# Two graph layers on one core: layer 0 scored by whole F32 products in place of products of high and low parts

### Which function is being tuned?

```python
def _L0_gnn_ref(x, adjacency_mask, Wq, Wk, Wv, Wo, bo):
    q = split_heads(x @ Wq)
    k = split_heads(x @ Wk)
    v = split_heads(x @ Wv)
    sim = jnp.einsum('bhid,bhjd->bhij', q, k) * scale
    sim = jnp.where(adjacency_mask[:, None, :, :], sim, neg)
    attn = jax.nn.softmax(sim, axis=-1)
    out = jnp.einsum('bhij,bhjd->bhid', attn, v)
    return out.transpose(0, 2, 1, 3).reshape(...) @ Wo + bo
...
h = jnp.maximum(_layernorm(x, axis=-1), 0.0)
x = x + _L0_gnn_ref(h, adj, ...)
h = jnp.maximum(_layernorm(x, axis=-1), 0.0)
x = x + _L1_gnn_ref(h, adj, ...)      # cosines, second attention, adjacency product, relu
```

### Which lines change?

Queries and keys of layer 0 are copied whole out of PSUM (by VectorE in the first slots, else by ScalarE, which before copied them to the staging buffer), and are no longer split. A step's two heads are scored by one F32 product each, in place of the four F32R products high-high, high-low, low-high and low-low. GpSimd's two operations for each q0 and k0 part, and their places in the staging buffer, are gone. Scores now wait for the copy out of PSUM.

```diff
-SPLIT_BY_DVE = ("h0_turn", "q0", "k0", "fold")
-SPLIT_TASKS = ("h0_turn", "q0", "k0", "h1_turn", "q1", "k1", "n_turn")
+SPLIT_BY_DVE = ("h0_turn", "fold")
+SPLIT_TASKS = ("h0_turn", "h1_turn", "q1", "k1", "n_turn")
+
+WHOLE_TASKS = ("q0", "k0")
...
-        q0_parts, k0_parts = sb("q0_parts", [P, DC, 2, tokens], F32R), sb("k0_parts", [P, DC, 2, tokens], F32R)
+        q0, k0 = sb("q0_sb", [P, DC, tokens]), sb("k0_sb", [P, DC, tokens])
...
                     if u.tile == 0:
-                        wait_parted(pe, "q0", u.graph, u.chunk)
-                        wait_parted(pe, "k0", u.graph, u.chunk)
-                    for n, (a, b) in enumerate(((0, 0), (0, 1), (1, 0), (1, 1))):
-                        for v, dst in zip(pair, banks):
-                            rows = slice(D0 * v.j, D0 * v.j + D0)
-                            made = nc.tensor.matmul(dst[:, :], q0_parts[rows, u.chunk, a, q], k0_parts[rows, u.chunk, b, :],
-                                                    start=n == 0, stop=n == 3)
-                            if n == 3:
-                                made.then_inc(scores_ready, 1)
+                        wait_out(pe, "q0", u.graph, u.chunk)
+                        wait_out(pe, "k0", u.graph, u.chunk)
+                    for v, dst in zip(pair, banks):
+                        rows = slice(D0 * v.j, D0 * v.j + D0)
+                        nc.tensor.matmul(dst[:, :], q0[rows, u.chunk, q], k0[rows, u.chunk, :],
+                                         start=True, stop=True).then_inc(scores_ready, 1)
...
+                elif key in plan.whole_by_dve:
+                    nc.vector.tensor_copy((q0 if task == "q0" else k0)[:, part, :], src[:, :]).then_inc(emptied, 1)
...
+                elif task in WHOLE_TASKS:
+                    nc.scalar.copy((q0 if task == "q0" else k0)[:, part, :], src[:, :]).then_inc(emptied, 1)
```

More of the change, by code:

```diff
@@ L164, in __init__ @@
         self.split_by_dve = {t: n for n, t in enumerate(t for t in self.by_bank if t in early)}
+        self.whole_by_dve = {(task, g, part) for here in HEAD_FILLS.values() for task, g, part, _ in here if task in WHOLE_TASKS}
         self.bank_no = {t: n for n, t in enumerate(self.by_bank)}
@@ L178, in __init__ @@
         for t in self.by_bank:
-            engine = "dve" if t in self.split_by_dve else EMPTIES.get(t[0], "act")
+            engine = "dve" if t in self.split_by_dve or t in self.whole_by_dve else EMPTIES.get(t[0], "act")
             emptied[engine] += 1
@@ L342, in parts_of @@
                 return h_high[:, part, :], h_low[:, part, :]
-            if task in ("q0", "k0"):
-                dst = q0_parts if task == "q0" else k0_parts
-                return dst[:, part, 0, :], dst[:, part, 1, :]
             which = ("q1", "n_turn", "k1").index(task)
```

### Where does the old version spend its time?

The page is one execution under the profiler, slowest core; times in us unless marked ns, Lnnn a source line. Parts: engine busy times, 40 slices in busy tenths (PEclk is TensorE's granted clock), DMA queues, the critical chain, the costliest instruction groups (busy, mean ns, idle before and its releaser), DMA issues.

```text
span 1599.7 us, 43839 instructions
## 1 busy us (share of the span) xinstructions
PE 1495.7 (94%) x15660; PEld 1179.7 (74%) x15660; DVE 1094.4 (68%) x3423; ACT 1135.4 (71%) x2696; POOL 991.6 (62%) x1298
## 2 busy tenths in 40 slices
PE   6988999999999999999999999999999999999897
PEld 5766778777777777778777777777778777777765
DVE  5535767667577776767667577676767667577787
ACT  3543777777767777777777777777777777778587
POOL 3566774857667575774847667575774847664520
PEclk9999999999999999999999999999999999999999
DMA  4004323242222333233233212333223233213250
GB/s 132 15 15 169 114 111 121 110 146 112 98 72 106 146 120 116 71 120 118 108 146 115 108 58 106 146 120 119 77 114 117 107 146 117 107 37 137 96 224 15
DMA packets 88965, 173.25 MB, mean 108 GB/s; under 512 B 12464, under 2 KB 55984, under 8 KB 88752
## 3 DMA queue, kind: packets, MB, share of 16 engines
q1 hardware_dynamic: 88752, 170.46, 28.6%
HBM read 27.81 MB, written 8.39 MB: 23 GB/s over the span
## 4 chain that ended last, share of the span: by engine, by line
PE 57%; POOL 22%; ACT 10%; issue 8%; DVE 2%; DMA 0%; POOLq 0%; DVEq 0%; ACTq 0%
PE work L464 14%; PE turn L444 13%; PE score L478 7%; ACT prob L777 5%; PE score L490 5%; PE work L518 4%; PE score L485 4%; POOL parts L903 4%; POOL prob L954 4%; PE work L602 4%; PE work L524 4%; POOL inv_norm L931 3%; PE work L444 3%; POOL parts L901 2%; POOL h_low L903 2%
## 5 line engine op out<-in xcount | busy, mean ns | idle before, releaser
L645 DVE CUSTOM_DVE_ANT_0 prob<-score,mask_sb 128x512 f32<-128x512 f32 x768 | 522.3, 683 | 338.1 <-PE score L485 209.4
L786 ACT COPY prob_t<-turn 128x512 f32<-128x512 f32 x768 | 448.0, 585 | 281.9 <-PE turn L444 279.8
L777 ACT ACTIVATE prob<-prob,row_min 128x512 f32<-128x512 f32 x768 | 561.4, 731 | 112.6 <-DVE row_min L645 108.4
L444 PE MATMUL turn<-ident,prob 128*128 128x128 f32 x3072 | 467.6, 275 | 55.0 <-POOL prob L954 39.2
L444 PEld LDWEIGHTS turn<-ident,prob 128*128 128x128 f32 x3072 | 370.2, 140 | 168.0 <-POOL prob L954 60.7
L657 DVE SCALAR_TENSOR_TENSOR prob<-score,prob 128x512 f32<-128x512 f32 x512 | 350.7, 687 | 8.0 <-PE score L490 4.0
L954 POOL TENSOR_SCALAR prob<-prob,sum 128x512 f32<-128x512 f32 x256 | 177.5, 696 | 103.1 <-DVE sum L653 94.7
L485 PE MATMUL score<-stacks 128*128 128x512 f32 x512 | 236.9, 463 | 1.2 <-DVE row_min L645 1.1
L490 PE MATMUL score<-stacks 128*128 128x512 f32 x512 | 219.8, 437 | 0.9 <-DVE prob L657 0.7
L478 PE MATMUL score<-k_parts,q_parts 64*128 64x512 f32 x1024 | 153.9, 419 | 1.6 <-DVE k_parts L712 1.6
L777 ACT ACTIVATION_READ_ACCUMULATOR prob<-prob,row_min 128x1 f32 x768 | 150.4, 196 | 0.0
(11 more groups left out here) (107 smaller groups left out, 2219.5 us busy)
## 6 DMA issues: line engine op xcount, KB each, us to landing
stacks<-parts SPq DMA_DIRECT2D x384, 256.0 KB, 2.5
stacks<-parts SPq DMA_DIRECT2D x256, 128.0 KB, 2.5
tok<-x_dram SPq DMA_DIRECT2D x16, 512.0 KB, 3.5
adj_raw<-adj_dram SPq DMA_DIRECT2D x32, 256.0 KB, 4.7
x_kept<-x_dram SPq DMA_DIRECT2D x16, 512.0 KB, 4.1
out_dram<-x_kept SPq DMA_DIRECT2D x16, 512.0 KB, 2.9
tok_v<-wq_dram SPq DMA_DIRECT2D x1, 256.0 KB, 4.1
tok_v<-wk_dram SPq DMA_DIRECT2D x1, 256.0 KB, 4.9
```

Of the source, the lines that this page charges most:

```text
L444: return nc.tensor.transpose(dst, src, ident[:, :])
L645: nc.vector.tensor_tensor_reduce(out=prob[:, r, :], in0=score_bank[plan.score_ring[u.n] % SCORE_BANKS][:, :], in1=(mask0, mask1)[layer][:, ...
L777: nc.scalar.activation(prob[:, r, :], prob[:, r, :], ACT.Exp, bias=row_min[:, r:r + 1], scale=-1.0, accum_out=total).then_inc(exped, 1)
L786: nc.scalar.copy(prob_t[:, u.n % TURN_RING].rearrange("p c q -> p (c q)"), turn_bank[u.n % 2][:, :]).then_inc(turn_copied, 1)
```

### How fast was the old version?

| | |
|---|---|
| median of three runs | 1596.66 us (1596.43 to 1599.52) |
| the profiled execution, time / span | 1601.45 us / 1599.7 us |
| mean granted TensorE clock | 0.993 |
| PE busy | 1495.7 us, 94% of the span |
| weight loads busy (PEld) | 1179.7 us, 74% |
| ACT busy | 1135.4 us, 71% |
| DVE busy | 1094.4 us, 68% |
| POOL busy | 991.6 us, 62% |
| chain that ended last | PE 57%, POOL 22%, ACT 10%, issue 8%, DVE 2% |

### Faster or slower?

Faster: a run takes 1.8% less time than it did.

The kernel after takes 1568.82 us, the median of four runs (1566.95 to 1569.24), against 1597.01 us before: a ratio of 0.9818, 95% interval 0.9801 to 0.9835, or 28 us less. The forecast was faster, by 78 us; the time lies above its range, and the gain is 0.36 of what was forecast.

A forecast was written before the change was run, and what follows sets the result against it. The prediction took TensorE as the bound: 90 us from cheaper score products, minus 20 for new waits, plus 8 for freed GpSimd, about 78 us less. It forecast 1519 us, range 1494 to 1561 us.

The forecast's parts named there:

- the price of a whole F32 product: Layer 0 scores: 256 columns cost 0.24 us, 512 columns 0.48; with overlap 128 steps give back some 90 us.
- other whole F32 group: Whole F32 products sharing the array by columns, cited as overlapping too, at 34 ns for 128 columns.
- That the two heads overlap: Layer 0 score step, rows 0 to 63 and 64 to 127: about 0.5 us overlapped; otherwise 0.96 us, some 30 us gained.
- a slower case: Layer 0 scores: no overlap and twice the price, 1.9 us a step, about 1685 us; slower by over 0.2%: chance 0.04.
- The freed GpSimd: Layer 0 query and key splits leave GpSimd, so TensorE waits less for scaled probabilities: 5 to 10 us gained.
- The 20 us taken off for new waits: After shorter score steps, TensorE reaches transposes earlier and waits more for ScalarE's copies and exponentials: 20 us lost.
- TensorE bounds the kernel: Where the change acts, TensorE is busy 90.8 of 95 us; ScalarE 69.9, VectorE 65.5, GpSimd 63.1.

### Why was the prediction wrong in size and right in direction?

**Main cause.** The change takes 28 us off, and most of it, 20.9 us, comes from GpSimd, which no longer splits queries and keys, so that TensorE waits less for its scaled probabilities. A kernel without the splits in which TensorE still made four F32R products a head took 1576.25 us, against 1597.12 before. Whole F32 products alone, with the split left on GpSimd, are worth 7.4 us (1597.12 to 1589.73 us). The forecast was 78 us less, nearly all of it from cheaper products; so its direction came true mostly for a reason that it had put at 8 us.

**The step that failed: the price of a whole F32 product.** The prediction divided the busy time of the out_proj products (61.5 us of whole F32, 256 columns) by the count of their group, 256, and took 0.24 us for one product; from this it gave a step of scores (two heads, 512 columns) 0.5 us and the whole change of products 90 us. The group counts records, and a whole F32 product leaves two: the source makes 128 such products, not 256. One with 256 columns costs 0.43 us (1.73 us for four of them), not 0.24. The F32R groups and the transposes have one record a product (1024 scores, 3072 transposes), so by count alone the two kinds can't be compared. The prediction's other whole F32 group shows it too: 4096 records for 2048 products, so 68 ns a product and not the 34 that the prediction read. A step of two overlapped products of 512 columns takes 1.06 us to the next product, 0.07 us less than the eight F32R products with 1.13 (the prediction's 1.20 for these was busy time, which counts the modelled end of the last ones as well). Over 128 steps that is 9 us, and 7.4 us by the kernels' times, where the prediction had 90.

In the Trainium skill, the page "FP8 and Floating Point Precision", section TensorE Precision Notes, says that true FP32 goes through the array in four passes, high and low of each operand. By that rule the hardware does in one instruction what the kernel did in four, and the step should change little; the time agrees, with 1.06 us against 1.13. The four passes themselves the trace does not show: it has two records a product.

**That the two heads overlap** was right. In rows 0 to 63 and 64 to 127 of the array the first records of the two whole F32 products start 7 ns apart, and the step takes 1.06 us; without overlap two products of 512 columns would take 1.7 us, an estimate from the measured 0.43 us for 256. The Trainium skill has this in "TensorE: Matmul & The Clock Gate", Part 3: Packing small matmuls, as starts about 4 ns apart in different row groups; here the F32R pairs start 3 ns apart, and the whole F32 pairs 7 ns, a little more. The prediction also named a slower case, with a product at twice its price (0.48 us for 256 columns) and no overlap, 1.9 us a step: its price was near the measured 0.43, but the heads overlap.

**The freed GpSimd was put far too low**, at 5 to 10 us, and measured 20.9. The prediction named the right wait, that of the transposes for GpSimd's scaled probabilities, but gave no reason for the size. The gain sits in few places. In each body four casts and subtractions, two of them on keys, stood directly ahead of one scaling and two more ahead of the next; with those on keys gone, both scalings end early enough, and two waits a body vanish, 26 in all. Each shows 0.40 us of idle time but costs 0.6 us by the starts of TensorE's groups (from cosine product to transposes 0.80 us, then 0.23), since the view of waits counts only what lies beyond the modelled end of the product before. A 27th wait, of 3.4 us, vanishes ahead of the steady bodies. With the GpSimd operations put back into spare memory that no product reads, the time was 1589.54 us, 20.7 us above the kernel after: 1.25 us more in each of thirteen bodies, and 4.4 us more in the stretch ahead of them. So their time in GpSimd's queue ahead of the scaling was the cost, not anybody's need of their result. Whether the same work at a later place in the queue would cost nothing, no run shows.

**The 20 us taken off for new waits** had next to nothing to be taken from, with 9 us gained in the steps: the two halves of the change, 7.4 and 20.9 us, add up to 28.3 us, and one wait a body grows by 0.06 us. That there is such a loss on a large gain is right, but not where it falls. With two F32R products a head, a step took 0.66 us, nearer the 0.5 us that the prediction had thought, and the kernel 1533.66 us: 35 of the 51 us gained in the steps beyond the kernel after arrived, and some 16 us were lost. The prediction expected the loss in waits for ScalarE's copies and exponentials; the transposes' waits for ScalarE stayed at 13.1 us (13.3 in the kernel after), while those for GpSimd's probabilities grew from 26.3 to 31.4 us, and the projections' waits for its low parts from 7.2 to 9.5. Against the kernel before, that kernel's steps are 60 us shorter (0.47 us each), the freed GpSimd gives 20.9 and some 17 us are lost. So with a step as cheap as assumed the prediction's sum would have come near, but in part by luck: it had 90 for the steps and 8 for GpSimd.

**What set the end.** TensorE bounds the kernel, as the prediction said: of 95 us it was busy 90.8 before and 91.3 after. But a bound of 94% doesn't say that time comes only from its own work; three quarters of this gain (20.9 of 28.3 us) came from an engine that was 62% busy.

### What carries over to other kernels?

Before a price per product is read off a group, divide by the products that the source makes, not by the group's count: whole F32 products appear twice, F32R products and transposes once, and here one pair of whole F32 products took 1.06 us where four F32R pairs of the same width took 1.13. So four split products and one whole product of the same operands are near a tie on TensorE, and what decided here is the work of splitting on another engine. For an engine off the main path, look at the order of its queue where the bound engine waits for it: a result that is needed soon is worth trying ahead of one that is not. Here the work ahead of it was taken away, not moved.

### What did the runs show of the hardware that was not expected?

- A whole F32 product is two records, with 64 rows as with 128, 0.216 us from one to the next at 256 columns (1.73 us for eight). Both records of one head start about 7 ns after those of the other.
- Four F32R pairs take 1.13 us and one whole F32 pair 1.06, though the whole F32 pairs need half as many weight loads (512 for 1024): TensorE's weight loads are busy 47.8 us less (1179.7 to 1131.9), while the steps gain 9 us, as the loads mostly ran under products.
- Two waits of TensorE a body for GpSimd cost 0.6 us each where the profile shows 0.4 us idle.
